# Looking up one-hot-selected tables with plain fp32 products on the tables as loaded

### What does this kernel compute?

```python
e = stack([tbl_f[ids[:, f]] for f in range(26)], axis=1)      # 512 x 26 x 128, fp32
combined = concatenate([dense[:, None, :], e], axis=1)        # 512 x 27 x 128
inter = einsum('bfd,bgd->bfg', combined, combined)[:, IU0, IU1]   # 351 pairs
h = concatenate([dense, inter, dense], axis=1)                # 512 x 607
h = maximum(h @ W_top1 + b_top1, 0)                           # 512 x 512
h = maximum(h @ W_top2 + b_top2, 0)                           # 512 x 256
y = h @ W_top3                                                # 512 x 1
```

### What was edited?

Each table is multiplied as it was loaded, in fp32, by fp32 selects: eight products a table instead of sixteen. The high and low parts, their copies in PSUM and the rounded identity are gone, with their semaphores. VectorE still makes seven selects of a table and ScalarE the eighth; for every table but the first, three of VectorE's seven (before: two, from the fourth table on) compare with row numbers held in PSUM. The turnings of groups 1 and 2 of chunk 2, and the bookkeeping around them, come later: group 1 after the grams of chunk 1, group 2 after the first products of layer 1.

```diff
@@ -88,31 +87,12 @@
         return [slice(0, KS // 2), slice(KS // 2, KS)] if i == 0 else [slice(0, KS)]
-    def parts_done(i, k=KS - 1):
-        return i + 1 if i == 0 and k < KS // 2 else i + 2
-    LOW_BEFORE = [[4, 6], [2], [3]] + [[4]] * (NS - 3)
-    COPY_AFTER = [7] + [4] * NS
     assert KS == 8
-    K_GROUPS = [[[0, 1, 2, 3], [4, 5, 7], [6]] if i == 0 else [[k] for k in range(KS)] for i in range(NS)]
-    AGAINST_PSUM = [[]] * 3 + [[1, 5]] * (NS - 3)
-    COPIED_BY_ACT = [2, 4, 6, 8, 10]
-    def act_copies(i):
-        return sum(t <= i for t in COPIED_BY_ACT)
-    def pe_copies(i, k=KS - 1):
-        return parts_done(i, k) - act_copies(i)
+    BY_ACT = [7]
+    BY_DVE = [k for k in range(KS) if k not in BY_ACT]
+    ORDER = BY_DVE[:-1] + BY_ACT[:-1] + BY_DVE[-1:] + BY_ACT[-1:]
+    AGAINST_PSUM = [[]] + [[1, 3, 5]] * (NS - 1)
     FIRST_GRAM = 2 * GROUPS
@@ -147,11 +127,9 @@
         row_int = sb("row_int", [P, KS], int32)
         row_id = sb("row_id", [P, KS])
         minus_row_id = sb("minus_row_id", [P, KS])
-        select = [sb(f"select{i}", [P, KS, B], fp32r) for i in range(2)]
+        select = [sb(f"select{i}", [P, KS, B]) for i in range(2)]
         table_memory = sb("table_memory", [P, max(RAW * KS * D, TWO * PAIR * COLS)])
         table = table_memory[:, 0:RAW * KS * D].rearrange("p (r k d) -> p r k d", r=RAW, k=KS)
-        table_hi = [sb(f"table_hi{i}", [P, KS, D], fp32r) for i in range(2)]
-        table_lo = [sb(f"table_lo{i}", [P, KS, D], fp32r) for i in range(2)]
         rows = sb("rows", [P, 2, NG, D])
@@ -344,9 +316,9 @@
                 everywhere = ids_select[i:i + 1, :].broadcast_to([P, B])
                 if i >= RAW:
-                    sp.wait_ge(lo_done, parts_done(i - RAW))
-                    sp.wait_ge(select_done, (KS - 1) * (i - RAW + 1))
-                    sp.wait_ge(select_act, i - RAW + 1)
+                    sp.wait_ge(table_used, i - RAW + 1)
+                    sp.wait_ge(select_done, len(BY_DVE) * (i - RAW + 1))
+                    sp.wait_ge(select_act, len(BY_ACT) * (i - RAW + 1))
@@ -429,33 +401,20 @@
         @block.scalar
         def _(act):
-            def split(i):
+            def select_act_part(i):
+                act.wait_ge(ids_rep_in[i % RAW], 16 * (i // RAW + 1))
+                if i >= 1:
+                    act.wait_ge(select_act, len(BY_ACT) * i)
+                for at, k in enumerate(BY_ACT):
+                    nc.scalar.activation(distance[:, at, :], ids_rep[:, i % RAW, :], ACT.Abs,
+                                         bias=minus_row_id[:, k:k + 1]).then_inc(distance_done, 1)
                 if i >= 2:
                     act.wait_ge(table_used, i - 1)
-                for ks in parts(i):
-                    if ks.stop < KS:
-                        act.wait_ge(first_part_in, 16)
-                    else:
-                        act.wait_ge(table_in[i % RAW], 16 * (i // RAW + 1))
-                    nc.scalar.copy(table_hi[i % 2][:, ks, :], table[:, i % RAW, ks, :]).then_inc(hi_done, 1)
-            def select_last(i):
-                act.wait_ge(ids_rep_in[i % RAW], 16 * (i // RAW + 1))
-                if i >= 1:
-                    act.wait_ge(select_act, i)
-                nc.scalar.activation(distance[:, :], ids_rep[:, i % RAW, :], ACT.Abs,
-                                     bias=minus_row_id[:, KS - 1:KS]).then_inc(distance_done, 1)
-                act.wait_ge(distance_done, i + 1)
-                nc.scalar.activation(select[i % 2][:, KS - 1, :], distance[:, :], ACT.Relu, bias=1.0,
-                                     scale=-1.0).then_inc(select_act, 1)
-            def copy_hi(i):
-                act.wait_ge(hi_done, parts_done(i))
-                act.wait_ge(lo_done, parts_done(i - 1))
-                nc.scalar.copy(both[:, :, :], table_hi[i % 2][:, :, :]).then_inc(hi_copied_act, 1)
+                for at, k in enumerate(BY_ACT):
+                    act.wait_ge(distance_done, len(BY_ACT) * i + at + 1)
+                    nc.scalar.activation(select[i % 2][:, k, :], distance[:, at, :], ACT.Relu, bias=1.0,
+                                         scale=-1.0).then_inc(select_act, 1)
             def place_dense(c):
@@ -507,31 +466,25 @@
                     nc.scalar.activation(h1[:, m, :], layer1_place(c, m), ACT.Relu,
                                          bias=b1[:, m:m + 1]).then_inc(h1_act, 1)
-            split(0)
             act.wait_ge(row_id_done, 2)
-            select_last(0)
-            split(1)
-            select_last(1)
+            select_act_part(0)
+            select_act_part(1)
             for i in range(NS):
                 if i % 2 == 1:
                     place_two(i - 1)
                 elif i == NS - 1:
                     place_last()
-                if i + 2 < NS:
-                    split(i + 2)
-                    if i + 2 in COPIED_BY_ACT:
-                        copy_hi(i + 2)
                 for n in range(turned_by[i - 1] if i else 0, turned_by[i]):
                     if not on_vector(n):
                         place_group(n)
                 if i + 2 < NS:
-                    select_last(i + 2)
+                    select_act_part(i + 2)
                 if i == NS - 2:
                     for c in range(CHUNKS):
                         place_dense(c)
             keep(0)
+            keep(1)
             place_group(index_of[2, 1])
-            keep(1)
             load_second(0)
             keep(2, range(FILLS - 1))
@@ -561,9 +514,7 @@
                 dve.wait_ge(ids_rep_in[i % RAW], 16 * (i // RAW + 1))
                 if i >= 2:
                     dve.wait_ge(table_used, i - 1)
-                for k in range(KS - 1):
-                    if k in LOW_BEFORE[i]:
-                        split(i, parts(i)[LOW_BEFORE[i].index(k)])
+                for k in BY_DVE:
                     if k in AGAINST_PSUM[i]:
                         nc.vector.tensor_tensor(select[i % 2][:, k, :], ids_rep[:, i % RAW, :],
                                                 row_in_psum[:, k:k + 1].broadcast_to([P, B]),
@@ -571,15 +522,6 @@
                     else:
                         nc.vector.tensor_scalar(select[i % 2][:, k, :], ids_rep[:, i % RAW, :], row_id[:, k:k + 1],
                                                 None, ALU.is_equal).then_inc(select_done, 1)
-            def split(i, ks):
-                if i in COPIED_BY_ACT:
-                    dve.wait_ge(hi_copied_act, act_copies(i))
-                else:
-                    dve.wait_ge(hi_copied, pe_copies(i, ks.start))
-                nc.vector.tensor_tensor(table_lo[i % 2][:, ks, :], table[:, i % RAW, ks, :],
-                                        both[:, ks, :], ALU.subtract).then_inc(lo_done, 1)
             def number_last():
@@ -650,8 +592,6 @@
                                                accum_out=y[:, c:c + 1]).then_inc(y_done, 1)
             nc.vector.memset(zeros[:, :], 0.0).then_inc(zeros_done, 1)
-            dve.wait_ge(ident_done, 2)
-            nc.vector.tensor_copy(ident_r[:, :], ident[:, :]).then_inc(ident_r_done, 1)
             dve.wait_ge(row_int_done, 1)
             nc.vector.tensor_copy(row_id[:, :], row_int[:, :]).then_inc(row_id_done, 1)
@@ -691,39 +631,23 @@
         @block.tensor
         def _(pe):
-            def copy_hi(i, ks):
-                pe.wait_ge(hi_done, parts_done(i, ks.start))
-                if i >= 1:
-                    pe.wait_ge(lo_done, parts_done(i - 1))
-                for half in range(ks.start, ks.stop, KS // 2):
-                    four = slice(half, half + KS // 2)
-                    op = nc.tensor.matmul(both[:, four, :].rearrange("p k d -> p (k d)"), ident_r[:, :],
-                                          table_hi[i % 2][:, four, :].rearrange("p k d -> p (k d)"),
-                                          start=True, stop=True)
-                op.then_inc(hi_copied, 1)
             def look_up(i):
                 if i >= BANKS:
                     pe.wait_ge(table_placed, (i - BANKS) // 2 + 1)
-                for ks in K_GROUPS[i]:
-                    for part, done in ((table_hi, hi_done), (table_lo, lo_done)):
-                        if part is table_lo and ks[-1] == COPY_AFTER[i] and i < NS - 1 and i + 1 not in COPIED_BY_ACT:
-                            copy_hi(i + 1, parts(i + 1)[0])
-                        if part is table_lo and i == 0 and ks[0] == 0:
-                            copy_hi(0, parts(0)[1])
-                        for k in ks:
-                            if k in (ks[0], KS // 2) if i == 0 else k == 0:
-                                pe.wait_ge(done, parts_done(i, k))
-                            if part is table_hi and k < KS - 1:
-                                pe.wait_ge(select_done, (KS - 1) * i + k + 1)
-                            elif part is table_hi:
-                                pe.wait_ge(select_act, i + 1)
-                            op = nc.tensor.matmul(
```

(28 more changed lines are left out.)

### Where does the old version spend its time?

The page is one execution under the profiler, slowest core; times in us unless marked ns, Lnnn a source line. Parts: engine busy times, 40 slices in busy tenths (PEclk is TensorE's granted clock), DMA queues, the critical chain, the costliest instruction groups (busy, mean ns, idle before and its releaser), DMA issues.

```text
span 103.2 us, 2667 instructions
## 1 busy us (share of the span) xinstructions
PE 95.7 (93%) x1062; PEld 77.6 (75%) x1062; DVE 69.4 (67%) x152; ACT 58.1 (56%) x90; POOL 63.1 (61%) x70
## 2 busy tenths in 40 slices
PE   5999999998999999999997999989879999998980
PEld 2357787886888688878785999878759988896960
DVE  4389999999999999999952957453315136331232
ACT  4068789799959969997995476062021221340020
POOL 3877778777777777777777777777777500022000
DMA  1999699876687778897677247374385521121000
GB/s 18 215 366 399 183 344 230 233 301 183 257 238 206 283 120 296 189 362 216 189 211 214 87 111 169 92 202 120 87 171 147 142 54 43 45 64 24 0 0 1
DMA packets 11403, 17.57 MB, mean 170 GB/s; under 512 B 5898, under 2 KB 6170, under 8 KB 11392
## 3 DMA queue, kind: packets, MB, share of 16 engines
q1 hardware_dynamic: 7959, 12.78, 42.4%
q0 software_dynamic: 1984, 3.97, 13.4%
q10 hardware_dynamic: 1449, 0.67, 2.4%
HBM read 15.71 MB, written 1.70 MB: 169 GB/s over the span
## 4 chain that ended last, share of the span: by engine, by line
PE 52%; DVE 23%; DMA 12%; issue 4%; SPq 3%; ACTq 2%; ACT 1%; DVEq 0%
PE gram L723 20%; DVE select L572 11%; DMA pairs_scratch<-products 8%; PE mlp L832 6%; PE gram L823 5%; DVE table_lo L581 5%; PE mlp L806 5%; DVE select L568 4%; PE gram L775 4%; PE gram L761 3%; PE turned L737 3%; PE mlp L701 2%; DMA pair_rows<-last_scratch 2%; SPq L280 2%; PE gram L806 2%
## 5 line engine op out<-in xcount | busy, mean ns | idle before, releaser
L415 POOL DMA_INDIRECT rows<-in_every_table,ids x30 | 31.8, 1060 | 9.9 <-issue 8.8
L421 POOL DMA_INDIRECT rows<-in_every_table,ids_every x30 | 29.2, 973 | 9.1 <-issue 9.1
L723 PE MATMUL gram<-select,table_lo 128*128 128x512 f32 x88 | 34.2, 397 | 0.5 <-DVE table_lo L581 0.5
L723 PE MATMUL gram<-select,table_hi 128*128 128x512 f32 x88 | 34.4, 400 | 0.0
L572 DVE TENSOR_SCALAR select<-ids_rep,row_id 128x512 fp32r<-128x512 int32 x61 | 27.2, 487 | 1.5 <-DMA ids_rep<-in_ids_select 1.5
L723 PEld LDWEIGHTS gram<-select,table_lo 128*128 128x128 f32 x88 | 16.5, 188 | 5.2 <-DVE table_lo L581 1.7
L723 PEld LDWEIGHTS gram<-select,table_hi 128*128 128x128 f32 x88 | 16.5, 188 | 3.0
L441 ACT CAST table_hi<-table_memory 128x1024 fp32r<-128x1024 f32 (+1 forms) x12 | 11.8, 981 | 8.1 <-DMA table_memory<-in_table_rows 4.2
L581 DVE TENSOR_TENSOR table_lo<-table_memory,mlp 128x1024 fp32r<-128x1024 f32 (+1 forms) x12 | 13.5, 1122 | 0.5 <-PE mlp L701 0.5
L761 PE MATMUL gram<-feats 128*54 128x54 f32 x384 | 11.3, 214 | 0.7 <-issue 0.3
L761 PEld LDWEIGHTS gram<-feats 128*54 128x54 f32 x384 | 10.5, 130 | 1.7 <-issue 1.2
(11 more groups left out here) (61 smaller groups left out, 89.7 us busy)
## 6 DMA issues: line engine op xcount, KB each, us to landing
table_memory<-in_table_rows SPq DMA_DIRECT2D x10, 512.0 KB, 5.5
ids_rep<-in_ids_select SPq DMA_DIRECT2D x11, 256.0 KB, 4.4
pairs_scratch<-products SPq DMA_DIRECT2D x4, 216.0 KB, 3.0
w1p<-in_w_pairs SPq DMA_DIRECT2D x3, 252.0 KB
table_memory<-in_table_rows SPq DMA_DIRECT2D x2, 256.0 KB, 4.3
w1d<-in_w_dense SPq DMA_DIRECT2D x2, 256.0 KB, 3.9
w<-in_w SPq DMA_DIRECT2D x2, 256.0 KB
rows<-in_every_table,ids POOLq DMA_INDIRECT x30, 5.0
```

The source lines that it names most:

```text
L415: pool.indirect_dma_start(rows[:, c % 2, n, :], None, every_table, bass.IndirectOffsetOnAxis(ids[:, col:col + 1], 0), element_offset=first ...
L421: pool.indirect_dma_start(rows[:, c % 2, n, :], None, every_table, bass.IndirectOffsetOnAxis(ids_every[:, c - FIRST_STRIPPED, n:n + 1], 0) ...
L723: op = nc.tensor.matmul(looked_up_place(i), part[i % 2][:, k, :], select[i % 2][:, k, :], start=(part is table_hi and k == ks[0] == 0), st ...
```

### What were the times without the change?

| | |
|---|---|
| measured time, median of 3 runs | 105.64 us (105.0 to 105.79) |
| the profiled execution's own time | 105.01 us |
| its span | 103.2 us |
| TensorE busy | 95.7 us (93%) |
| VectorE busy | 69.4 us (67%) |
| ScalarE busy | 58.1 us (56%) |
| GpSimd busy | 63.1 us (61%) |
| granted clock of TensorE | 1.00 |

### Faster or slower?

New time over old: 1.281, so slower.

The changed kernel takes 134.02 us (median of 10 runs, 132.68 to 134.82); the kernel before, timed beside it, takes 105.28 us (10 runs, 103.99 to 105.83). The ratio is 1.281 with a 95% interval of 1.274 to 1.289: slower by 28%. It leaves out executions over 1.5% above the fastest of the same kernel, so it isn't the quotient of the two medians (1.273).

A forecast was written before the change was run, and what follows sets the result against it. TensorE was taken as sole limit from the end of the warm-up. Start 7.0, tables 76.6 and transposes 3.4 us end look-ups near 87; a 47.9 us tail less 1.8 gives span 133, plus 2.4: 135.5 us, range 131.5 to 139.5.

The forecast's parts named there:

- Half the products are not half the work: Look-ups: fp32 makes two passes a product; 16 passes of 0.435 us, about 7.0 us a table in place of 3.7.
- Everything lies on TensorE's path: Look-ups: all of a table's 7.0 us lies on the path; TensorE is sole limit from the end of the warm-up.
- End of the look-ups: Start at 7.0 us, 11 tables 76.6, thirty transposes 3.4: look-ups end near 87 us instead of 55.3.
- A gain of 1.8 us after the look-ups: Tail after look-ups, 47.9 us before: fewer competing gathers and a second store brought forward by moved turnings take off 1.8.
- Between span and time: Whole kernel: 2.4 us between span and measured time, added to a span of 133 us.
- The other side: Look-ups: 512-column fp32 pass at rounded rate, 0.23 us; tables keep 3.66 us, kernel about 101 us; faster by over 1%: 3%.

### Why was the prediction right, and where it was not?

**Outcome.** 135.5 us was forecast (131.5 to 139.5) and 134.02 measured. The direction and the main mechanism held. One term of the sum, the gain behind the look-ups, was not borne out by further profiles; that the first pair of profiles differs by its very amount is luck as far as the runs show.

**Main cause.** A plain fp32 product of 512 columns is two passes of 0.429 us each, and the two rounded products that it replaces were passes of 0.23 us. There are 176 look-up passes in either kernel. TensorE is the limit of the look-ups throughout in the changed kernel; in the first profile of the kernel before it was from 34 us on, and VectorE set the pace until then. 176 x (0.429 - 0.233) is 34.5 us more. Against that stand 4.2 us that went away with the halves, of copies into PSUM and of waits for VectorE; this is what remains when the rest is taken off, and no run splits it. The look-ups grew by 30.4 us net (48.44 to 78.83 us). The number that shows it: with the same count of passes, the same selects and waits, and only the type put to the rounded one (an identity in place of the table, so that it computes something else in the same number of passes), the kernel took 100.58 instead of 134.02 us, a table 3.73 instead of 6.87 us, and all look-ups 44.21 instead of 78.83 us.

**Half the products are not half the work: right.** It was read from layer 2 of the kernel before, which has 16 products in the program and 32 matmuls in the profile, eight of them of 256 columns in 1.89 us. An eighth of that is 0.236 us; the forecast's 0.22 us comes out when the last pass's own 0.38 us is taken off, which leaves seven distances of 0.216 us, and the chain of that kernel gives the same, 1.73 us for eight. The forecast for 512 columns, 0.43 to 0.45 us, was put in at 0.435 and measured 0.429. With each product cut into two of 256 columns the kernel took 134.48 us, 0.216 us a pass: the price goes by columns, so the scaling was sound. The Trainium skill, "FP8 and Floating Point Precision", section "TensorE Precision Notes", describes true fp32 as "4 passes through PE array" over high and low parts. The trace agrees in the price only roughly: it shows two matmuls a product, together 0.858 us, 3.7 times one rounded product of 0.233 us.

**Everything lies on TensorE's path: right.** After the warm-up the changed kernel's chain holds only look-up passes and turnings until 85.96 us. VectorE (69.4 to 60.8 us busy) and ScalarE (58.1 to 41.7) were relieved, but beyond the 4.2 us above that bought nothing: VectorE waits 31.4 us for TensorE to free its buffers. For the same reason the dearer comparisons with PSUM cost nothing. The step read the kernel before as bound by VectorE until about 34 us and by TensorE after it; the two engines were closer than that, for with two later turnings moved the chain of that kernel stayed on VectorE until 52.0 us, while its look-ups ended at 55.9 us instead of 55.4.

**End of the look-ups: 87 forecast, 85.96 measured.** Eleven tables at 6.87 instead of 6.96 us (16 passes at 0.435) are 1.0 us less. Thirty turnings took 3.3 us, 3.4 forecast.

**A gain of 1.8 us after the look-ups: not borne out, though two profiles side by side seem to confirm it.** The step was that TensorE's idle time there (put at 2.6 us; the two stretches of the profile named for it, 64 to 68 and 72 to 76 us, hold 1.7) would shrink, because transfers of the pairs would no longer compete with gathers and the moved turnings would bring the second store forward. The first profiles show 47.8 us before and 45.9 us after. But a second profile of the same kernel before shows 46.4 us, and its second chunk's store gave way to the loads after 4.00 us instead of 5.86, with the gathers running; a second profile of the changed kernel shows 46.4 us too. TensorE's idle time doesn't tell the kernels apart either: up to 2 us before the end of the span it is 3.9 and 3.3 us in the two profiles of the kernel before, 3.2 and 3.5 us in those of the changed one. The store wasn't brought forward: its issue comes 11.3 us after the last turning between tables before (66.71 against 55.43) and 11.2 us after it now (97.16 against 85.96), since SyncE first issues the loads of the first chunk. The turnings moved alone in the old kernel left its time as it was (104.19 us, ratio 1.0001, interval 0.997 to 1.004).

Most of the 1.8 us, 1.4, was thus one slow store in one execution of the kernel before. Why it was slow stays open, and so does how often it is: of 23 timed executions of that kernel seven took 105.5 us or more and fifteen 104.7 or less, and no trace tells whether such a store sets the two groups apart. A gain below 1.8 us on average is therefore not excluded. A single profile was too little ground for a term of this size.

**Between span and time: 2.4 us forecast, 1.8 measured.** The 2.4 was the difference of a median of several runs (105.64) and the span of another execution (103.2). The profiled execution's own time, 105.01 us, gives 1.8, and the changed kernel has nearly the same, 1.9 (133.77 against 131.9). With 0.6 too much here and 1.0 too much in the look-ups, the forecast came out 1.5 us high.

**The other side, about 101 us if a pass of 512 fp32 columns ran at the rounded rate: did not happen, but it was priced well.** With rounded passes in all 176 places the changed kernel does take 100.58 us, though with some luck: its warm-up ended 0.9 us earlier than the 7.0 us of the sum, and its stretch after the look-ups was 1.0 us longer than the 47.9.

### What carries over to other kernels?

Count matmuls in the profile, not products in the program, and price a change of type by passes and columns: here one plain fp32 product cost as much as 3.7 rounded ones of the same columns, and splitting a table into two rounded halves was the cheaper way to the same sum while TensorE was the limit. Work saved beside the passes (the casts, the subtraction, the copies) is worth what it held up, here 4.2 us, against 34.6 us added to the engine on the path. And take small terms from a second profile of the same kernel, or leave them out: one slow transfer made most of what looked like 1.8 us of gain.

### What did the runs show of the hardware that was not expected?

The rounded pass is not half of a fp32 pass. Sixteen rounded passes of 512 columns took 3.73 us, 0.233 us each, or 0.455 ns a column; fp32 passes took 0.429 us, 0.838 ns a column, and with 256 columns 0.216 us, 0.844 ns. Half of a fp32 pass would be 0.215 us, so that a rounded pass carries about 0.018 us more. No run here tells where that comes from.

The mean duration of a matmul misleads. In the changed kernel it is 592 ns where passes follow each other every 429 ns, and with 256 columns 379 ns where they follow every 216 ns; only pieces of the chain, divided by their count, gave the price. Busy shares mislead as well: TensorE was 93% busy before and is 95% busy now, in a kernel that is 28% slower. The Trainium skill, "Perfetto Trace Analysis", section "Identifying the Most-Contended Engine", warns that the busy share of matmuls is no good measure of the distance to the roofline and names, beside the use of the peak rate (MFU), the busy share of the weight loads instead. The trace agrees for the weight loads in this change: their share fell from 75% to 57%. With the products cut in two it rose to 82% (109.0 of 132.6 us) at the same time for the kernel, so that share too has to be read beside the columns of a pass.

In the kernel with rounded passes TensorE stood still within the grams of the first and of the second chunk, for 0.54 and 1.24 us, for which the profile names no releaser, and its stretch after the last table was 48.9 us (50.35 to 99.2):

```profile
51.53 3.04 PE gram L691 x116
54.57 0.54 issue
55.11 3.35 PE gram L691 x125
58.47 1.24 issue
59.70 0.61 PE gram L691 x15
```

This stays open; the comparison of the passes does not rest on it, since they end at 50.35 us.
